# A selective scan stage on one core: eight of sixteen states turned through TensorE in place of five, turned back by accumulating transposes

**Profile.** The page is one execution under the profiler, slowest core; times in us unless marked ns, Lnnn a source line. Parts: engine busy times, 40 slices in busy tenths (PEclk is TensorE's granted clock), DMA queues, the critical chain, the costliest instruction groups (busy, mean ns, idle before and its releaser), DMA issues. The chain is left out here.

```text
span 4897.8 us, 49536 instructions
## 1 busy us (share of the span) xinstructions
PE 4208.9 (86%) x16112; PEld 2393.5 (49%) x16120; DVE 3498.2 (71%) x3891; ACT 2223.7 (45%) x3966; POOL 2663.7 (54%) x1559
## 2 busy tenths in 40 slices
PE   8998987799999369979928888888888887988887
PEld 6776875444444124433315555555555553435554
DVE  5554438522377555559878999999999997955777
ACT  1211115322354721048746766666766664523433
POOL 4545965000033011028878999999999986632221
PEclk9999987699999689989969999999999999999999
DMA  3333235222377855435562151151251217720110
GB/s 108 96 92 80 79 103 169 88 101 105 129 284 278 322 220 206 154 123 184 190 217 75 61 185 61 61 175 66 66 171 66 69 42 256 279 86 9 35 35 35
DMA packets 365651, 631.95 MB, mean 129 GB/s; under 512 B 67431, under 2 KB 152840, under 8 KB 353363
## 3 DMA queue, kind: packets, MB, share of 16 engines
q1 hardware_dynamic: 327234, 585.22, 34.2%
q10 hardware_dynamic: 38160, 43.56, 2.5%
HBM read 400.53 MB, written 228.15 MB: 128 GB/s over the span
## 5 line engine op out<-in xcount | busy, mean ns | idle before, releaser
L2313 POOL TENSOR_TENSOR sc_X<-sc_Bm,sc_w 128x1024 f32<-128x1024 f32 x512 | 1193.3, 2368 | 101.0 <-DVE sc_A L2489 41.6
L2437 PE MATMUL sc_yp<-sc_Z,sc_idn 128*128 128x512 f32 x1408 | 674.9, 602 | 22.7 <-DVE sc_Z L2494 20.8
L1375 PE MATMUL ff_ps<-ffn_R,hand_w 128*128 128x512 f32 x1536 | 662.8, 594 | 0.7 <-ACT ffn_R L1414 0.7
L2335 ACT ACTIVATE sc_A<-sc_dt,keep_A 128x1024 f32<-128x1024 f32 x512 | 575.1, 1123 | 162.8 <-DVE sc_Z L2494 83.3
L1375 PEld LDWEIGHTS ff_ps<-ffn_R,hand_w 128*128 128x128 f32 x1536 | 292.0, 191 | 365.9 <-issue 364.4
L2365 ACT ACTIVATE sc_hT<-sc_tp,sc_ct 128x128 f32<-128x128 f32 x1280 | 362.8, 366 | 174.4 <-PE sc_tp L2417 173.3
L2437 PEld LDWEIGHTS sc_yp<-sc_Z,sc_idn 128*128 128x128 f32 x1408 | 248.5, 191 | 272.8 <-issue 209.6
L2424 PEld LDWEIGHTS sc_yp<-sc_idn,sc_hT 128*128 128x128 f32 x2560 | 306.6, 192 | 113.2 <-ACT sc_hT L2365 80.1
L2424 PE MATMUL sc_yp<-sc_idn,sc_hT 128*128 128x128 f32 x2560 | 317.8, 277 | 15.4 <-ACT sc_hT L2365 15.4
L2494 DVE TENSOR_TENSOR sc_Z<-sc_A,sc_Cm 128x1024 f32<-128x1024 f32 x256 | 313.5, 1224 | 8.8
L2489 DVE TENSOR_TENSOR_SCAN sc_A<-sc_A,sc_X 128x1024 f32<-128x1024 f32 x128 | 292.1, 2282 | 32.1 <-ACT sc_A L2335 27.7
(11 more groups left out here) (423 smaller groups left out, 8096.3 us busy)
## 6 DMA issues: line engine op xcount, KB each, us to landing
sc_Bm<-d_xd SPq DMA_DIRECT2D x64, 512.0 KB, 7.6
ffn_gate_d<-ff_o SPq DMA_DIRECT2D x96, 256.0 KB, 2.3
ffn_up_d<-ff_o SPq DMA_DIRECT2D x96, 256.0 KB, 6.2
ffn_g_d<-ff_z SPq DMA_DIRECT2D x24, 1024.0 KB, 6.4
ffn_R<-ffn_up_d SPq DMA_DIRECT2D x22, 1024.0 KB, 13.3
sc_Cm<-d_xd SPq DMA_DIRECT2D x44, 512.0 KB, 8.2
ffn_R<-ffn_g_d SPq DMA_DIRECT2D x19, 1024.0 KB, 10.5
hand_x<-d_x SPq DMA_DIRECT2D x16, 1024.0 KB, 7.2
```

Source lines behind the costliest of these rows:

```text
L1375: last = nc.tensor.matmul(ps[:, 2 + t % 6], w[:, k, h * P:(h + 1) * P], xt[:, n, k], start=(k == 0), stop=(k == KD - 1))
L2313: nc.gpsimd.tensor_tensor(X[:, k % RX], Bm[:, n], w[:, j % 2], ALU.mult).then_inc(db, 1)
L2335: nc.scalar.activation(A[:, k % 2], dt[:, j % 2], ACT.Exp, scale=keepA[:, n:n + 1]).then_inc(ex, 1)
L2437: last = nc.tensor.matmul(yp[:, e * TB:(e + 1) * TB], idn[:], Z[:, zed(n) % RZ, e * TB:(e + 1) * TB], start=(n == FIRST), stop=(n == NS - 1))
```

**Timings so far.**

- time, median of 3: 4896.74 us (4896.57 to 4897.34)
- profiled execution: span: 4897.8 us
- PE, busy share of the span: 86%
- VectorE (DVE): 71%
- GpSimd (POOL): 54%
- ScalarE (ACT): 45%
- first and last start of the stage's multiplications by C on VectorE: 2537.4 and 4031.6 us

**Task.**

```python
def step(h, inp):
    u_t, dt_t, B_t, C_t = inp
    dA = jnp.exp(jnp.clip(dt_t[..., None] * A, -20.0, 0.0))
    dB_u = jnp.clip(dt_t[..., None] * B_t[:, None, :] * u_t[..., None], -10.0, 10.0)
    h = jnp.clip(h * dA + dB_u, -100.0, 100.0)
    y = jnp.einsum('bds,bs->bd', h, C_t)
    return (h, y)
...
_, ys = jax.lax.scan(step, h0, xs)
```

**Modification.** States 0, 2, 4, ..., 14 (eight) now go through TensorE and ScalarE, 5 and 11 (two) through GpSimd, and the other six are multiplied on VectorE. The way back is no longer a plain product with the identity but a transposing one (`is_transpose=True`) that accumulates in `yp`. hT gets two buffers, H five slots in place of three, and TensorE takes up a product of VectorE two steps after its step, a folded or GpSimd state three steps after, across the border between groups. The copy of the finished sum out of PSUM moves to the third step of the next group.

```diff
@@ -2117,8 +2117,9 @@
 TC = 1024
 
 
-ON_POOL = (4, 7, 10)
-ON_PE = (0, 3, 6, 9, 12)
+ON_POOL = (5, 11)
+ON_PE = (0, 2, 4, 6, 8, 10, 12, 14)
+LATE = 3
 
 
 def scan_stage(nc, keepA, flag, ident, win_t, dt_d, w_d, xd_d, xt_d, y_d, z_d):
@@ -2131,7 +2132,8 @@
     CU = CB * NS
     NP, NE = len(ON_POOL), len(ON_PE)
     ND, NZ = NS - NP - NE, NS - NE
-    RX, RZ, RH = 4, 4, 3
+    RX, RZ, RH = 4, 4, 5
+    LAG_OWN, LAG_PE, LAG_POOL = 2, 3, 3
     TQ = TC // P
     FIRST = min(n for n in range(NS) if n not in ON_POOL + ON_PE)
     with ExitStack() as ctx:
@@ -2142,7 +2144,7 @@
         X = s.sb("X", [P, RX, TC])
         Z = s.sb("Z", [P, RZ, TC])
         H = s.sb("H", [P, RH, TC])
-        hT = s.sb("hT", [P, TQ, P])
+        hT = s.sb("hT", [P, 2, TQ, P])
         cr, ct = s.sb("cr", [NS, TC]), s.sb("ct", [P, 2, TQ, NS])
         xz, wz, zo = s.sb("xz", [P, KD, TB]), s.sb("wz", [P, KD, P]), s.sb("zo", [P, TB])
         yo = s.sb("yo", [P, TC])
@@ -2198,10 +2200,10 @@
 
             return k - turned(k)
 
-        def last_turned(k):
-
-            same = [m for m in ON_PE if m < k % NS]
-            return k // NS * NS + same[-1] if same else (k // NS - 1) * NS + ON_PE[-1]
+        def turned_before(k):
+
+            at = turned(k) - 2
+            return at // NE * NS + ON_PE[at % NE]
 
         def slot(n):
 
@@ -2216,7 +2218,7 @@
         def added(k):
 
             j, n = divmod(k, NS)
-            at = {m: (m + (3 if on_pe(m) else 2 if on_pool(m) else 0), on_dve(m), on_pool(m)) for m in range(NS)}
+            at = {m: (m + (LAG_PE if on_pe(m) else LAG_POOL if on_pool(m) else LAG_OWN), on_pe(m), on_pool(m)) for m in range(NS)}
             return j * NS + sum(at[m] <= at[n] for m in range(NS))
 
         def same_z(k):
@@ -2357,12 +2359,12 @@
 
                 i, _, n = place(k)
                 act.wait_ge(te, 1 + 2 * NE + turned(k) * 2 + h + 1)
-                if turned(k):
-                    act.wait_ge(mm, 1 + NS + added(last_turned(k)))
+                if turned(k) > 1:
+                    act.wait_ge(mm, 1 + NS + added(turned_before(k)))
                 act.wait_ge(ctk, 1 + i + 1)
                 for b in range(TQ // 2):
                     q = h * (TQ // 2) + b
-                    nc.scalar.activation(hT[:, q], tp[:, b * P:(b + 1) * P], ACT.Copy, scale=ct[:, i % 2, q, n:n + 1]).then_inc(tc, 1)
+                    nc.scalar.activation(hT[:, turned(k) % 2, q], tp[:, b * P:(b + 1) * P], ACT.Copy, scale=ct[:, i % 2, q, n:n + 1]).then_inc(tc, 1)
 
             def store(j):
                 i, c = divmod(j, CB)
@@ -2385,16 +2387,18 @@
                 carry(k)
                 if k + 2 < NU_:
                     decay(k + 2)
-                if n == NS - 1:
-                    store(k // NS)
                 if k % UZ == KD:
                     keep_z(k // UZ)
-                if on_pe(n - 1):
+                if on_pe((k - 1) % NS) and k > 0:
                     turn(k - 1, 0)
-                if on_pe(n - 2):
+                if on_pe((k - 2) % NS) and k > 1:
                     turn(k - 2, 1)
                 if n == 0 and c == CB - 1 and i + 1 < NCH:
                     columns(i + 1)
+                if n == LATE - 1 and k >= NS:
+                    store(k // NS - 1)
+            turn(NU_ - 2, 1)
+            store(NU_ // NS - 1)
             act.wait_ge(yst, 1 + NU_ // NS * 16)
 
         @block.tensor
@@ -2421,7 +2425,8 @@
 
                 pe.wait_ge(tc, 1 + turned(k) * TQ + TQ)
                 for b in range(TQ):
-                    last = nc.tensor.matmul(yp[:, b * P:(b + 1) * P], hT[:, b], idn[:], start=False, stop=False)
+                    last = nc.tensor.matmul(yp[:, b * P:(b + 1) * P], hT[:, turned(k) % 2, b], idn[:], start=False,
+                                            stop=(k % NS == ON_PE[-1] and b % (TQ // 2) == TQ // 2 - 1), is_transpose=True)
                 last.then_inc(mm, 1)
 
             def add(k):
@@ -2434,7 +2439,7 @@
                 if n == FIRST:
                     pe.wait_ge(yev, 1 + k // NS)
                 for e in range(TC // TB):
-                    last = nc.tensor.matmul(yp[:, e * TB:(e + 1) * TB], idn[:], Z[:, zed(n) % RZ, e * TB:(e + 1) * TB], start=(n == FIRST), stop=(n == NS - 1))
+                    last = nc.tensor.matmul(yp[:, e * TB:(e + 1) * TB], idn[:], Z[:, zed(n) % RZ, e * TB:(e + 1) * TB], start=(n == FIRST), stop=False)
                 last.then_inc(mm, 1)
 
             def gate(t, q):
@@ -2446,22 +2451,22 @@
                 nc.tensor.matmul(zp[:], wz[:, q], xz[:, q], start=(q == 0), stop=(q == KD - 1)).then_inc(zm, 1)
 
             rows(0, 0)
-            for k in range(NU_):
+            for k in range(NU_ + LATE):
                 i, c, n = place(k)
-                if n == 0 and c == CB - 1 and i + 1 < NCH:
+                if 0 < k <= NU_ and on_pe((k - 1) % NS):
+                    turn(k - 1, 0)
+                if 1 < k <= NU_ + 1 and on_pe((k - 2) % NS):
+                    turn(k - 2, 1)
+                if k < NU_ and n == 0 and c == CB - 1 and i + 1 < NCH:
                     rows(i + 1, k)
-                if on_pe(n - 1):
-                    turn(k - 1, 0)
-                if on_pe(n - 2):
-                    turn(k - 2, 1)
-                if on_pe(n - 3):
-                    fold(k - 3)
-                if on_pool(n - 2):
-                    add(k - 2)
-                if k % UZ < KD:
+                if LAG_OWN <= k < NU_ + LAG_OWN and on_dve((k - LAG_OWN) % NS):
+                    add(k - LAG_OWN)
+                if LAG_PE <= k < NU_ + LAG_PE and on_pe((k - LAG_PE) % NS):
+                    fold(k - LAG_PE)
+                if LAG_POOL <= k < NU_ + LAG_POOL and on_pool((k - LAG_POOL) % NS):
+                    add(k - LAG_POOL)
+                if k < NU_ and k % UZ < KD:
                     gate(k // UZ, k % UZ)
-                if on_dve(n):
-                    add(k)
 
         @block.vector
         def _(dve):
```

**Effect.** The changed kernel takes 4822.85 us, median of four (4819.14 to 4825.39), beside 4897.04 us for the kernel before (4896.57 to 4900.83). The profiled execution's span is 4823.6 us.

The account below looks back on a forecast made before the run. The prediction took VectorE to bound the scan stage, with the other engines fitting within its new 44.3 us per group. From 4897 us it took 78 for multiplications saved and added 12 for stalls: about 4831 us, between 4813 and 4872.

Parts of the forecast that it names:

- VectorE is the limit: Scan stage: VectorE, busy 198.8 of 200 us, sets the pace; two multiplications less in each of 32 groups save 78 us.
- The way back should be eight instructions in place of sixteen, 0.98 us.: TensorE, turned states: 0.98 in place of 1.95 us per state, which helps bring TensorE from 41.8 to 37.8 us per group.
- the strongest way to slower: TensorE: transposing way back costs as much as the product, 45.7 us per group, 48 with waits; 4935 us in all.
- GpSimd goes from 19 operations in 44.9 us to 18 in 42.5: GpSimd, per group of sixteen steps: one operation fewer, so it fits within VectorE's new 44.3 us.
- ScalarE fits with 37.5 us: ScalarE, per group: 30.7 us plus 24 more scaled copies of 0.28 us, and about two more where last columns are saved.
- 12 us term: Scan stage: allowance of 0.4 us per group for late ScalarE exponentials that stall VectorE through the two PSUM tiles.
- the likeliest case: Whole kernel: the predicted time of 4831 us, with chances of 0.89 faster, 0.04 within 0.2% and 0.07 slower.

**Why the prediction was right.**

**The main cause.** The changed kernel is 74 us faster, ratio 0.9844 (0.9831 to 0.9856), because VectorE, which does a scan for each of the 512 steps of the stage, has 192 multiplications by C of 1.225 us in place of 256. These are 78.4 us, and the stage, from the first to the last such multiplication, took 79.0 us less (1415.2 in place of 1494.2 us). The saving arrives only together with the cheaper way back: with 64 multiplications of the kernel before cut to one column it took 4903.7 us beside 4904.1, with the transposing way back alone 4888.5, with both 4839.1 beside 4905.7. Between the last multiplication and the next stage's first VectorE work 7.1 us were given back.

**"VectorE is the limit, and two multiplications less per group are worth 78 us if the other engines keep within 44.3 us per group."** The sum held. The condition was too weak. VectorE was busy 1180 of 1200 us in the kernel before, and TensorE only 1064, some 41 us per group; yet with the 64 multiplications cut and nothing put in their place nothing was gained. ScalarE stood in the copy of the finished sum until TensorE had added the last state (82.5 us in place of 45.3), the exponentials behind the copy came late, and VectorE waited for them (63.2 us in place of 12.9). With the way back made transposing as well, the copy's wait was 44.5 us again and the same cut paid. A second limit lay right behind the first, and the work per group does not show it.

**"The way back should be eight instructions in place of sixteen, 0.98 us."** It took 1.04 us, and TensorE came to 36.9 us per group where the forecast had 37.8. With the products put back alone as the way back of eight turned states, the kernel took 4992 us, 1.8% slower than the kernel before. The forecast named this as the strongest way to slower and priced it at 38 us above the kernel before; it was 88. It put TensorE at 45.7 us of work and 2.3 of waits per group. Measured were 43.3 us of work in groups of 49.3, so some 6 us per group in which TensorE stood. The Trainium skill, in "TensorE: Matmul & The Clock Gate", section "Terms", says that the transpose mode is four times faster for float32. The traces show half the instructions and 1.04 in place of 1.95 us for a state, not a quarter. Each of the eight instructions comes with a weight load of 0.14 us; what the loads and the products cost apart was not separated.

**"GpSimd goes from 19 operations in 44.9 us to 18 in 42.5."** This was listed as one that fits; it was close to a condition too. With the two multiplications cut and the transposing way back, but 19 operations on GpSimd, GpSimd was busy 1185 of 1200 us. Its operations started one every 2.31 us, 43.9 us for 19. That was the length of most groups in the first half of a sequence, where the changed kernel has 43.6, and VectorE waited 8.5 us for GpSimd from 2600 to 3900 us, where the kernel before has no such wait.

**"ScalarE fits with 37.5 us, and I allow 0.4 us of stalls per group, 12 us in all."** ScalarE came to 167.2 of 200 us, 37.0 per group at the new pace of 44.2. The forecast was -78 + 12 = -66 us. The added stalls did not come: VectorE's waits over the whole stage were 46 us before and after (from 2600 to 3900 us its waits for exponentials went from 13.5 to 18.1 us). In their place came 7.1 us behind the last multiplication, which the forecast didn't have. 2.9 of them are the later last copy of a sum out of PSUM; the cause of the other 4.2 is not shown. The stage's start and the rest of the program took 2.3 us less: -79.0 + 7.1 - 2.3 = -74.2. So the 12 us term was wrong in kind, and 4.8 us stood in its place. That is 7 of the 8 us between the likeliest case and the result; the last one is 79 in place of 78.

**What the forecast left out: the order.** It gave the new order no term and no risk. With VectorE's products summed one step behind in place of two, the otherwise same kernel takes 4892 us; with one hT buffer, 5195 us; with seven turned states and ring slots counted anew in each group, 4936 us, and 4851 with the slots counted on. The first two add no work to any engine; seven turned states add 39 us on VectorE, and the slots cost the other 85. With the old split of the states the new order and the transposing way back together take 4924 us, 35 more than the transposing way back in the old order: the new order saves nothing by itself. That the saving arrived nearly whole was therefore in part luck: the forecast's reason, that all engines fit by their busy time, holds for the first two of these slower kernels too.

**Where the next limit is.** The better of two kernels with nine turned states takes 4945 us: VectorE then waits 156 us for exponentials, which stand behind ScalarE's scaled copies, and ScalarE waits 126 us for the transposes. Seven take 4851 us, eight 4823.

**What to carry to other kernels.**

A busy share of 98% does not say that the other engines have room: one with 89% in fixed order can take back all that the busiest one is relieved of, so count each engine's work per group against the new pace, and then ask which hand-over at a group's end goes through an engine that others wait for; the count is the same for two kernels here that took 69 and 372 us more. A cheap test for that is to cut the disputed operation to one column with nothing in its place, before building its replacement; its result is wrong, but its time tells. Count ring slots through group borders, or make the users a multiple of the slots; one user too many cost 85 us here.

**What the runs showed of the hardware.**

Transposes of float32 can accumulate into PSUM in the place of products with the identity: eight of 128x128 took 1.04 us where the products took 1.95 us in sixteen instructions.

The granted TensorE clock in the stage was not the same in all kernels. From 2600 to 3800 us it was 1.00 in the kernel before (1064 us busy), the changed kernel (1000 us), seven turned states with the slots counted on (981 us) and the product as way back (1063 us). It was 0.99 with the two multiplications cut from the kernel before; 0.98 with the transposing way back alone (997 us), with seven turned states and the first slots (940 us) and with nine and the slots counted on (951 us); 0.97 with the two multiplications cut and the transposing way back, in the old order (1018 us) and in the new one (990 us); 0.96 with the old split in the new order (960 us) and with the sums one step behind (979 us); and 0.94 with one hT buffer (875 us) and with nine turned states and the first slots (902 us). These are means between the two levels of 1.2 and 2.4 GHz, so TensorE ran some of the time at the lower one.

In two falls that were looked at, TensorE had just stood still. With the transposing way back alone it waited 2.65 us for a scan, and the clock went from 1.00 (3109 to 3117 us) to 0.57 (3117 to 3121 us); the four instructions of a sum took 3.38 us there in place of 1.88. With the old split in the new order it waited 2.53 and 2.80 us, the clock was 0.53 from 3169 to 3176 us, and a sum took 3.71 us. Not every such wait has a fall behind it: with the sums one step behind, a sum took 1.96 us right behind a wait of 2.58 us, at a clock of 1.00.

The Trainium skill says in "TensorE: Matmul & The Clock Gate", section "Part 4: PE-mode transpose", that the full clock does not engage for work in transpose mode. In the changed kernel, where sixteen transposing instructions of a turned state stand between sums and gate products, the clock was 1.00; no run here had transposes alone. How much of the slower runs' time is the clock's was not separated.
